# Delta rule: two rounds' triangular inversions share each burst of 64x64 matmuls, four rounds in flight

## The diff under test

The six levels are split in two runs of three: the round `early` does levels 0 to 2, the round `late` (one ahead in the sequence of rounds) levels 3 to 5, and each burst of `measure` and of `double` holds the small matmuls of both. So there are six bursts per round in place of twelve, each up to twice as long; four rounds are in flight (`new`, `early`, `late`, `old`), and 35 windows run in place of 34. `defect_bank` and `r_bank` hold both rounds' halves side by side, and one ScalarE copy serves both. Level 0 reads a buffer of its own (`start`), and `inverse` is set to zero once. The windows of all engines are put in another order; among others the state's first steps of the round `late` stand at the end of the window. The convolution weights of all heads are loaded once, ahead of the layer, and a head's decay rows are asked for ahead of its projection weights.

```diff
-    HALF, DOUBLINGS = P // 2, 6
+    HALF, BURSTS = P // 2, 3
-        halves, defect = buf("halves", [P, 2, T, HALF]), buf("defect", [P, T, HALF])
+        start, halves, defect = buf("start", [P, T, P]), buf("halves", [P, 2, T, HALF]), buf("defect", [P, 2, T, HALF])
...
         def windows(window):
-            for head in range(H):
-                heads_windows(head, first=(head == 0))
-            window(None, (H - 1, B - 1), (H - 1, B - 2))
-            window(None, None, (H - 1, B - 1))
+            rounds = [(head, b) for head in range(H) for b in range(B)]
+            stages = [None] * 3 + rounds + [None] * 3
+            for w in range(len(rounds) + 3):
+                window(stages[w + 3], stages[w + 2], stages[w + 1], stages[w])
+        def wait_burst(engine, semaphore, early, late, n):
+            at = early[0] * B + early[1] if early else late[0] * B + late[1] + 1
+            at_least(engine, semaphore, at * BURSTS + n)
...
-                    wait(sp, in_ready[Z], 1, first, 0)
-                    sp.sem_inc(place_free, 1)
-                    wait(sp, conv_ready[V], 1, first, 0)
-                    sp.sem_inc(place_free, 1)
-                    if not isinstance(head, int):
-                        sp.dma_start(w_in[:], dram["w_in"][src, :, :, :]).then_inc(w_in_loaded, 16)
-                        sp.dma_start(w_conv[:], dram["w_conv"][src, :, :, :]).then_inc(w_in_loaded, 16)
                     wait(sp, d_ready, 1, first, 0)
                     sp.sem_inc(place_free, 1)
                     sp.dma_start(decay[:].rearrange("p t c -> p (t c)"), rows[src, 0, :, :].rearrange(
                         "h t c -> (h t c)").partition_broadcast(P)).then_inc(decay_loaded, 16)
+                    wait(sp, in_ready[Z], 1, first, 0)
+                    sp.sem_inc(place_free, 1)
+                    if not isinstance(head, int):
+                        sp.dma_start(w_in[:], dram["w_in"][src, :, :, :]).then_inc(w_in_loaded, 16)
...
-                def measure(r, k):
+                def measure(early, late, j):
+                    if early and j == 0:
+                        wait(pe, r_started, 1, early, 1)
+                        wait(pe, system_ready, 1, early, 1)
+                    elif early:
+                        wait(pe, early_updated, BURSTS, early, j)
+                    if late and j == 0:
+                        wait(pe, early_updated, BURSTS, late, BURSTS)
+                    elif late:
+                        wait(pe, late_updated, BURSTS, late, j)
+                    if early:
+                        x, w = halves[:, early[1] % 2], system[:, early[1] % 2]
+                        for t in range(T):
                             for rows in (TOP, BOTTOM):
+                                tick = nc.tensor.matmul(defects[rows, EARLY, t, :], x[rows, t, :] if j else start[rows, t, rows],
+                                                        w[rows, t, rows])
+                    if late:
+                        x, w, full = halves[:, late[1] % 2], system[:, late[1] % 2], inverse[:, late[1] % 2]
+                        for t in range(T):
+                            if j < BURSTS - 1:
+                                for rows in (TOP, BOTTOM):
+                                    tick = nc.tensor.matmul(defects[rows, LATE, t, :], x[rows, t, :], w[rows, t, rows])
+                            else:
+                                nc.tensor.matmul(defects[TOP, LATE, t, :], full[TOP, t, TOP], core.identity[TOP, TOP])
+                                tick = nc.tensor.matmul(results[TOP, LATE, t, :], w[BOTTOM, t, TOP], full[BOTTOM, t, BOTTOM])
                     tick.then_inc(defect_ready, 1)
...
+                def window(new, early, late, old):                     # TensorE
                     if old: to_state(old, 1)
+                    if early or late: double(early, late, 0)
+                    if old: from_state(old, 2)
                     if old: result(old, 1)
                     if new: project(new, Q)
+                    if old: solve(old, 2)
+                    if new: project(new, K)
                     if old: to_state(old, 2)
+                    if early or late: measure(early, late, 1)
+                    if old: from_state(old, 3)
                     if old: result(old, 2)
                     if old: solve(old, 3)
+                    if early or late: double(early, late, 1)
+                    if new: gram(new)
+                    if old: result(old, 3)
+                    if early or late: measure(early, late, 2)
                     if new: project(new, V)
                     if new: turn(new)
+                    if early or late: double(early, late, 2)
+                    if new: project(new, Z)
+                    if old: transpose_gated(old)
+                    if late: solve(late, 0)
                     if new: attend(new)
+                    if late: to_state(late, 0)
                     if old: project_out(old)
+                    if late: from_state(late, 1)
+                    if new or early: measure(new, early, 0)
+                    if late: result(late, 0)
+                    if late: solve(late, 1)
+                    if new: transpose_v(new)
                     if new: transpose_k(new)
...
+                def window(new, early, late, old):                     # VectorE
+                    if old: right_side(old, 1)
+                    if early and early != FIRST: tap(early, V, 3)
+                    if early: decayed_scores(early)
+                    if old: next_state(old, 1)
                     if old: right_side(old, 2)
+                    if late: update_late(early, late, 0)
+                    if early: update_early(early, late, 0)
+                    if new and new != FIRST: decays(new)
+                    if old: next_state(old, 2)
                     if new: tap(new, K, 1)
+                    if old: right_side(old, 3)
+                    if new: tap(new, K, 2)
+                    if new: tap(new, K, 3)
+                    if late: update_late(early, late, 1)
+                    if early: update_early(early, late, 1)
+                    if new: tap(new, Q, 1)
                     if new: first_x(new)
                     if old: mean(old)
+                    if new: tap(new, Q, 2)
+                    if new: tap(new, Q, 3)
+                    if old: gate_out(old)
+                    if late: update_late(early, late, 2)
+                    if new and new != FIRST: tap(new, V, 1)
                     if new: make_system(new)
+                    if early: update_early(early, late, 2)
                     if new and new != FIRST: tap(new, V, 2)
+                    if late: next_state(late, 0)
                     if old: add(old)
```

More of the change, by code:

```diff
@@ L2847, in by_half_tile @@
         def by_half_tile(bank):
-            return bank[:, 0:T * HALF].rearrange("p (t c) -> p t c", t=T)
+            return bank[:].rearrange("p (u t c) -> p u t c", u=2, t=T)
+        defects, results = by_half_tile(defect_bank), by_half_tile(r_bank)
+        EARLY, LATE = 0, 1
         def windows(window):
[L2852 to L2856, removed]
-            for head in range(H):
-                heads_windows(head, first=(head == 0))
-            window(None, (H - 1, B - 1), (H - 1, B - 2))
-            window(None, None, (H - 1, B - 1))
+            rounds = [(head, b) for head in range(H) for b in range(B)]
[5 more added lines that the diff above has]
+            at_least(engine, semaphore, at * BURSTS + n)
         def wait(engine, semaphore, per_round, r, n):
@@ L2916, in project @@
                     head, b = r
+                    if which in (K, Q):
+                        at_least(pe, w_in_loaded, head * 16 + 32)
                     if which == K:
-                        at_least(pe, w_in_loaded, head * 32 + 32)
                         wait(pe, k_decayed_ready, 1, r, 0)
@@ L2966, in turn @@
                     tick.then_inc(turned_ready, 1)
-                def measure(r, k):
[L2970 to L2977, removed]
-                            for rows in (TOP, BOTTOM):
[L2979 to L2984, removed]
-                    tick.then_inc(defect_ready, 1)
@@ new lines, in double @@
+                def double(early, late, j):
+                    wait_burst(pe, defect_copied, early, late, j + 1)
+                    if early:
+                        x = halves[:, early[1] % 2]
+                        for t in range(T):
+                            for rows in (TOP, BOTTOM):
+                                tick = nc.tensor.matmul(results[rows, EARLY, t, :], defect[rows, EARLY, t, :],
+                                                        x[rows, t, :] if j else start[rows, t, rows])
+                    if late:
+                        x = halves[:, late[1] % 2]
+                        for t in range(T):
+                            if j < BURSTS - 1:
```

(163 more changed lines are left out.)

44 lines of the change are left out of this document (4 added, 40 removed).

## The program it belongs to

```python
def step(S, inp):
    q_t, k_t, v_t, beta_t, alpha_t = inp
    S = S * alpha_t[..., None, None]
    kv = jnp.einsum('bhk,bhkv->bhv', k_t, S)
    S = S + jnp.einsum('bhk,bhv->bhkv', k_t, (v_t - kv) * beta_t[..., None])
    o_t = jnp.einsum('bhk,bhkv->bhv', q_t, S)
    return (S, o_t)
```

## Where the time went without the edit

| | before |
|---|---|
| time, median of 3 (lowest to highest) | 2486.94 us (2481.57 to 2487.68) |
| the profiled execution: its time, its span | 2484.24 us, 2482.5 us |
| PE busy in the span | 2285.3 us (92%) |
| DVE busy | 1675.3 us (67%) |
| ACT busy | 1324.4 us (53%) |
| POOL busy | 600.4 us (24%) |
| small matmuls of `measure`, PE records 1644.2 to 2335.7 us | about 690 us of the span hold the layer's rounds |

### Its profile

One profiled execution on the slowest core, in us unless ns is written; L12 is line 12 of the kernel. 1 busy time (PEld: TensorE's weight loads), 2 busy tenths in 40 slices (PEclk: granted clock), 3 DMA queues, 4 the chain that ended last, 5 costly groups with the idle time before them and its releaser, 6 DMA issues. The chain is left out here.

```text
span 2482.5 us, 48947 instructions
## 1 busy us (share of the span) xinstructions
PE 2285.3 (92%) x17497; PEld 1477.4 (60%) x17497; DVE 1675.3 (67%) x3859; ACT 1324.4 (53%) x3610; POOL 600.4 (24%) x541
## 2 busy tenths in 40 slices
PE   7998999899999998999989995679999999999887
PEld 4555665444444543566546653358877787887654
DVE  3667445566677767899579966457776777777533
ACT  5775222677777775777477743324444444444322
POOL 0000001000000002776087722213332333333200
PEclk9999899899999998999989998779999999999879
DMA  4100000000000000000000000011001001101000
GB/s 139 49 1 1 13 19 7 5 5 4 4 4 4 4 0 1 1 1 1 1 1 1 1 1 1 0 37 40 19 25 40 24 20 41 40 3 41 2 5 13
DMA packets 22786, 38.64 MB, mean 16 GB/s; under 512 B 5632, under 2 KB 15904, under 8 KB 20544
## 3 DMA queue, kind: packets, MB, share of 16 engines
q1 hardware_dynamic: 22592, 36.06, 4.6%
HBM read 34.87 MB, written 1.18 MB: 15 GB/s over the span
## 5 line engine op out<-in xcount | busy, mean ns | idle before, releaser
L810 DVE TENSOR_REDUCE full_neg_max<-psum 128x2 f32<-128x1024 f32 x128 | 156.7, 1224 | 97.6 <-PE psum L653 97.6
L760 ACT ACTIVATE full_probs<-psum,full_neg_max 128x512 f32<-128x512 f32 x256 | 174.6, 692 | 2.1 <-DVE full_neg_max L810 2.1
L664 PEld LDWEIGHTS psum<-identity,full_probs 128*128 128x128 f32 x1024 | 112.1, 140 | 96.3 <-issue 92.3
L653 PE MATMUL psum<-full_k_chan,full_q_chan 64*128 64x512 f32 x512 | 146.1, 648 | 0.9 <-ACT full_v_tok L727 0.7
L3228 DVE SCALAR_TENSOR_TENSOR delta_kq<-psum,rule_w_conv,delta_kq 128x511 f32<-128x511 f32 (+2 forms) x192 | 139.9, 743 | 2.9 <-ACT delta_kq L3101 2.7
L664 PE MATMUL psum<-identity,full_probs 128*128 128x128 f32 x1024 | 138.0, 278 | 1.3 <-ACT full_probs_t L753 1.3
L675 PE MATMUL psum<-full_probs_t,full_v_tok 128*64 128x512 f32 x512 | 137.6, 617 | 1.2 <-DVE full_heads_out_t L796 1.2
L2203 PE MATMUL psum<-window_w_qkv,xn_chan 128*128 128x512 f32 x192 | 121.4, 717 | 12.2 <-PEq L67 3.9
L748 ACT ACTIVATE full_probs<-full_probs,full_inverse 128x512 f32<-128x512 f32 x128 | 92.5, 723 | 74.3 <-DVE full_inverse L783 74.3
L457 POOL TENSOR_SCALAR full_join_rstd<-full_join_moments 128x4 f32<-128x4 f32 x4 | 0.9, 229 | 524.7 <-DVE full_join_moments L451 524.7
L818 DVE COPY full_probs_t<-psum 128x512 f32<-128x512 f32 x128 | 88.5, 691 | 54.5 <-PE psum L664 54.5
(11 more groups left out here) (417 smaller groups left out, 5978.2 us busy)
## 6 DMA issues: line engine op xcount, KB each, us to landing
delta_decay<-decay_rows SPq DMA_DIRECT2D x8, 1024.0 KB, 5.8
delta_product<-decay_rows SPq DMA_DIRECT2D x8, 1024.0 KB, 4.8
eight_w<-in_w_experts SPq DMA_DIRECT2D x8, 384.0 KB, 3.0
all_pairs_w_land<-in_w_attn SPq DMA_DIRECT2D x8, 256.0 KB, 2.6
rule_w_in<-in_w_in SPq DMA_DIRECT2D x8, 256.0 KB, 2.6
window_w_qkv<-in_w_qkv_local SPq DMA_DIRECT2D x2, 768.0 KB, 4.2
x_tok<-in_tokens SPq DMA_DIRECT2D x4, 256.0 KB, 3.7
past_weights<-in_w_attn SPq DMA_DIRECT2D x4, 256.0 KB, 4.3
```

The lines of the kernel that those rows point to most:

```text
L653: tick = nc.tensor.matmul(banks[:, h, :], q_chan[rows, seq % 2, bass.ts(i, P)], k_chan[rows, seq % 2, :])
L664: tick = nc.tensor.transpose(pt_banks[:, h, bass.ts(j, P)], probs[:, s % P_RING, h, bass.ts(j, P)], core.identity[:])
L760: nc.scalar.activation(probs[:, s % P_RING, h, :], score_banks[s % 2][:, h, :], ACT.Exp, bias=neg_max[:, s % STEPS, h:h + 1], accum_out=ro ...
L810: nc.vector.tensor_reduce(neg_max[:, s % STEPS, :], score_banks[s % 2], AX_X, ALU.max, negate=True).then_inc(max_ready, 1)
```

## Forecast, written ahead of the run

The prediction took TensorE, in its program order, to bound the delta rule; -73 (bursts) + 26 (waits) - 3 (loads) + 11 (window) = -39 us gave 2448 us, range 2425 to 2477 us.

## On the chip

The kernel now needs 2.3% less time.

| | before | after |
|---|---|---|
| median (lowest to highest) | 2487.31 us (2481.57 to 2489.53) | 2429.69 us (2426.43 to 2431.08) |
| ratio to before, 95% interval | | 0.977 (0.9751 to 0.9789) |
| span of the profiled execution | 2482.5 us | 2424.6 us |
| PE busy in the span | 2285.3 us | 2222.1 us |

The changed kernel is faster by 57.6 us. The point forecast was 2448 us, its range 2425 to 2477 us.

The account below looks back on a forecast made before the run.

Parts of the forecast that it names:

- The price of a burst: TensorE enters and leaves the 64x64 form six times fewer per round: 0.38 us a pair, 73 us saved in all.
- The term for what is given back: TensorE waiting for convolved keys, both updates ahead of a burst and the state: 0.8 us a round, 26 us lost.
- The strongest case for a slower kernel: Each of six merged bursts waits 0.5 us for a late VectorE update: 3 us a round, about 2520 us; slower 0.08.
- The loads: Decay rows asked for earlier: of VectorE's 14.3 us wait in six heads, at most 3 us gained for TensorE.
- The extra window: One more window that fills and drains, about half a round: 11 us lost.

## Review

### Why the prediction was right in direction and too small

The main cause of the gain is TensorE's time per burst of 64x64 matmuls. TensorE was, and is, occupied all through the steady rounds: a round of 21.48 us before, 19.61 us after, with the same matmuls. Summed from the start of one weight load to the next over a steady round, the bursts took 7.33 us before and 6.46 after, the full matmuls 14.15 and 13.16: with six bursts in place of twelve, 0.88 us less inside the bursts and 1.00 us less around them, which is the whole 1.87 us. Cutting five of the six merged bursts in two again, with windows, rounds in flight and loads of the changed kernel, brought the steady round to 21.31 us and the kernel to 2480.7 us. One merged burst was left in that run; with it cut too, at the same price, the round would take about 21.65 us (an estimate). So the deeper pipeline and the new order gain nothing in the steady round by themselves; they are what makes two rounds' bursts ready at the same time.

Point by point:

- **The price of a burst held.** The prediction took 0.20 us for entering the 64x64 form, and 1.04 us for 32 loads in one burst in place of 2 x 0.61: 0.38 us for each pair of bursts, 73 us in all. In the changed kernel the full matmul ahead of a burst takes 0.42 us where others take 0.22, and 32 loads take 1.08 us, so a pair saves 0.14 to 0.15 + 0.20, or 0.34 to 0.35 us; cutting a burst gave back 0.34 us on average. Six pairs in 32 rounds make 65 to 67 us. The Trainium skill, TensorEngine Tiling (Array Packing), section Tiling Modes, says that a change of the tiling mode drains the engine. The trace agrees that a change costs time: the 0.2 us ahead of each burst, and the 0.16 us by which the last half of a burst (0.62 us) exceeds the half in front of it (0.46 us).
- **The term for what is given back was the step that failed.** The prediction put 0.8 us a round, 26 us in all, for TensorE waiting on a fuller VectorE and on bursts that answer to two updates. Between 1800 and 2240 us the trace of the changed kernel has no wait of PE at all, though DVE is busy 82.9 of 100 us. Some waiting is in the loader's steps: a `result` ahead of a `solve` stands 0.42 us (2003.48 to 2003.90 us), where its loads take 0.22. Taken as the measured price of the bursts, 2.04 to 2.10 us a round, less the 1.87 us won, what is given back is about 0.2 us a round, 5 to 7 us. The strongest case for a slower kernel counted a 0.76 us wait of the loader, for an update, as idle time of PE; at that moment PE was streaming a projection (1999.56 to 2000.58 us) and the burst's loads began at 2000.52 us. From the last load of that projection to the burst it is 0.95 us, to another full matmul 0.62 us; with 0.20 us of that for entering the form, the wait cost at most 0.13 us.
- **The loads were under-counted.** The prediction gave 3 us for asking for the decay rows earlier, since TensorE hardly idled in the row it read: 98.9 of 100 us. But the 1.1 us left in a stretch with one change of head are 7 to 8 us over the seven changes. The intervals between residual adds show 10.1 us more at these changes, and with that part of the change alone the kernel before took 2473.4 us, 11.2 us less (6 to 14).
- **The extra window: the size held, the content was another.** 11 us were forecast for filling and draining, and 13.5 - 2.7 = 10.8 us were measured; that they agree is in part luck. Of the 13.5 us before the first residual add, 1.4 us is a later start of the layer's first projection (1610.68 and 1612.11 us), 3.8 us more pass from there to the first scan of decays, 2.0 us to level 0 and 6.3 us to the add. Only the last fits a round that passes one window more, and no run isolates it. The 3.8 us (26.8 and 30.6 us) come from the first window's gate scores standing ahead of the K projection: with the scores behind it this stretch took 23.6 us, or 26.7 with 3.1 us added for scores that ran at a higher granted clock. There the first scan came 8.2 us earlier; 1.3 us of that is an earlier start of the layer and 3.1 us the clock, which leaves about 4 us. The kernel took 2421.5 us, 8.2 us less, but how much of that is the order's is not settled: at the first residual add 5.6 us of the scan's 8.2 us were left.

By these sizes the sum -73 + 26 - 3 + 11 = -39 us becomes about -66 + 6 - 10 + 11 = -59 us, and 57.6 us were measured. The second term is what remains of the measured round, so this agreement proves nothing by itself; the evidence is the kernel with five bursts cut, whose round grew by 1.70 us.

What the order of the merged kernel is worth was not foreseen: with four small groups of full matmuls ahead of the bursts rather than behind them, the round took 22.49 us and the kernel 2517.4 us, slower than before the change. TensorE then waited for the next state, for a bank and for the convolution of Q. The bursts are also what TensorE does until these arrive.

### What to carry to other kernels

On an engine that is occupied in program order, count the changes of form, and not the matmuls alone: here two bursts of 64x64 matmuls run as one saved 0.34 to 0.35 us at no change of work, and a merge needs only a second, independent stage whose bursts are ready at the same time. Read the gaps between successive loads and the intervals between two occurrences of the same instruction through all rounds; an average over a stretch makes little of what comes back only at every fourth round. Before moving a burst, see which neighbour uses it to wait.

### What the runs showed of the hardware

The eight loads of a burst on one quarter of the array (L3012, or L2997 before) hold TensorE as long as 16 loads shared by two quarters, as the loader's timeline of the changed kernel shows near 2010 us:

```profile
2009.96 0.54 PEld L3012 LDWEIGHTS psum<-delta_corner,delta_first_turned 64*64 64x64 f32 x8
...
2010.57 0.97 PEld L2929 LDWEIGHTS psum<-rule_w_in,xn_chan 128*128 128x128 f32 x8
```

It is 0.61 us from the first of the 8 loads to the next full matmul, and 0.62 us for 16 loads in the burst shown further up. The Trainium skill, TensorEngine Tiling (Array Packing), section Tiling Modes, says that different tiles can load weights and multiply in parallel; the trace agrees, and the off-diagonal level, which uses one quarter for its second matmuls, gets no such overlap.

The 32 narrow gate matmuls took 6.85 us in executions whose granted clock was 0.50 in that stretch (the 1.2 GHz level), and 3.74 us where it was 0.76 on average. The order of the program is not what sets this: in the order of the kernel before they took 6.85 us in one execution (at 0.50) and 4.07 us in another, where the granted clock was 0.85 between 1611 and 1615 us.
